# Layer-0 attention heads: diagonal exponentials added on GpSimd, projection columns joined, maxima and rotations spread over the period

## The chip, the cores and the metric

One core of one Trainium2 chip runs the whole program in one launch. The metric is the device time of the program in microseconds (us). Five engines work side by side, each through its own list of instructions in order: TensorE (PE) multiplies matrices, VectorE (DVE), ScalarE (ACT) and GpSimd (POOL) work on tiles, SyncE (SP) issues the DMAs. They wait for each other only through semaphores, which are written by hand here.

## The reference

Two transformer layers over `x` of 8 batches x 512 positions x 128 features. The change touches layer 0's attention alone: 16 heads of width 8, relative positions, softmax over 512 keys.

```python
q = (xn @ Wq + bq).reshape(B, S, H, dh)          # k, v alike; B=8, S=512, H=16, dh=8
p = (pe @ Wp).reshape(S, H, dh)                  # pe: sines and cosines of the position
content = jnp.einsum('bihd,bjhd->bhij', q + u_bias, k)
pos = _relative_shift(jnp.einsum('bihd,jhd->bhij', q + v_bias, p))
attn = jax.nn.softmax((content + pos) * scale, axis=-1)
head = jnp.einsum('bhij,bjhd->bihd', attn, v)
```

The rest of the program (projections before it, a mixture of experts behind it, a second layer) is the same in both kernels, but for three weight loads.

## The kernel before

**Groups and periods.** The stage works on 32 groups (NG): one batch x 4 heads (GH) each. Each engine has a function for it (h0_t for PE, h0_v for DVE, h0_g for POOL, h0_a for ACT, h0_sp for SP), with a `period(g)` in which the exponentials of group g are made while the preparations of groups g+1, g+2 and g+3 run. Periods 0 to 5 are written out, then a loop of 6 periods runs three times, then the rest is written out.

**What PE does in a period.** 16 places s = 0 to 15 (key block jb = s // 4, head h = s % 4). At each place stands an `exp_unit`: scores of 128 keys x 512 queries of one head into one of three exp banks (`exp_ring`). After every fourth one `exp_diag` makes the second form of the scores on the diagonal blocks of four heads, and ACT turns all of them into exponentials (`prob`, `prob_diag`). Ahead of the exp_unit stand the preparations, which share three other PSUM banks (the front ring):

- `max_unit`, 20 for each group: scores of which DVE takes row maxima (L1105, every fifth L1109). Two per place in places 0 to 9, for group g+1.
- `rotate`, 8 for each group (g+3): turned queries, which DVE multiplies by cosines and sines into rot_c and rot_s. One pair at each of the places 10 to 13.
- `project`, 2 for each group: pair 1 of group g+2 at place 2, pair 0 of group g+3 at place 15. POOL has added rot_c and rot_s into `a_full` before it (`add`, L1170). Each ends with two matmuls of one column (L959) into an extra bank.
- `turn` (g+1) at place 11: turns the maxima into rows.
- `values`: exponentials times values into out_bank0, at places 2 (the last block of group g-1), 6, 10 and 14 (blocks 0 to 2 of g). It multiplies `prob` (L1031) and then `prob_diag` (L1034), and waits for h0_cut.

The front ring is filled in the order of a list, FRONT; each entry takes the bank of the entry three before it and waits until that one has been read. The list has 31 entries, so its last and its first entry share a bank.

**What the others do.** DVE takes the front banks in the same order. ACT makes exponentials in order; before place 3 it copies the projection of pair 1 out (`evict`, L1240 and L1241), at place 5 the finished output of group g-1, at the end of the period the projection of pair 0. POOL does, in this order: `cut(g-1, 3)`, `split_pair` of pair 0 and of pair 1 of group g+2 (each a cast and a subtraction, L1180 and L1182), `cut(g, 0)`, `cut(g, 1)`, two `add`, `cut(g, 2)`, two `add`. A `cut` zeroes one triangle of the diagonal block in `prob` (L1190) and the other in `prob_diag` (L1197). SP issues the loads, `assemble(g+2)` (8 DMAs that need both splits), `load_rot(g+4)`, `send_max(g+1)` (5 DMAs that need DVE's negated maxima). Names in the trace are those of the banks' first tenants: exp, expdiag and max for the front and the exp ring, maxdiag for out_bank0, outsum for the extra bank; kx, qx and kt are the assembled operands.

Of the kernel before, what the change touches and what calls it, by code (L numbers as in the profile page):

```python
# [30 lines left out]
ALU = mybir.AluOpType  # L31
# [3 lines left out]
P = 128  # L35
# [37 lines left out]
def build(nc, a, out):  # L73
    with ExitStack() as ctx:
# [46 lines left out]
        w1w = sb("w1w", [P, 4 * P])  # L121
# [5 lines left out]
        up1_w = sb("up1_w", [P, HID])  # L127
        down1_w = sb("down1_w", [P, HC, D])
# [27 lines left out]
        def barrier(eng, k):  # L156
# [35 lines left out]
                       (w1w[:, :], a["w1w"]), (rows[:, :], a["rows"]), (wmod[:, :, :], a["wmod"]),  # L192
# [147 lines left out]
        a_full = [hsb(f"a_full{i}", [P, S]) for i in range(GH)]  # L340
        a_f32 = hsb("a_f32", [P, 2, 2, HALF + 1])
        a_hi, a_lo = hsb("a_hi", [P, 2, 2, HALF + 1], BF16), hsb("a_lo", [P, 2, 2, HALF + 1], BF16)
        prob = [hsb(f"prob{i}", [P, GH, S]) for i in range(2)]
        prob_diag = [hsb(f"prob_diag{i}", [P, GH, P]) for i in range(2)]
# [9 lines left out]

        xt = sb("xt", [P, S])
# [114 lines left out]
        def elements(t, stages):  # L470

            if isinstance(t, int):
# [24 lines left out]
                     (up1_w[:, :], a["up1_w"]), (down1_w[:, :, :], a["down1_w"]),  # L497
# [207 lines left out]
        def proj_t(pe):  # L705
# [59 lines left out]
            for t in range(B, B + PROJ_STAGES - 1):  # L765
# [20 lines left out]
        h0_cut, h0_pv_done, h0_copied = Count("h0_cut"), Count("h0_pv_done"), Count("h0_copied")  # L786
# [16 lines left out]
        def front_place(kind, off, u):  # L803

            return FRONT_AT[(kind, off, u)] % RING

        def earlier_tenant(at):

            if at >= RING:
# [7 lines left out]
                 + [("rot", 2, u) for u in range(N_ROT)] + [("proj", 2, 0)])  # L817
        OFF = {("proj", 0): 3, ("proj", 1): 2}
# [10 lines left out]
        def front_free(pe, g, kind, off, u):  # L829

            index = front_place(kind, off, u)
            if isinstance(g, int) and g < 0:
                def place(x):
                    return front_place(x[0], {"max": 1, "turn": 1, "rot": 3}.get(x[0], OFF.get((x[0], x[2]))), x[2])

                before = [x for x in START[:START.index((kind, g + off, u))] if place(x) == index]
                if not before:
                    return front_bank[index]
                was, n, was_u = before[-1]
            else:  # L840
                at, back = earlier_tenant(FRONT_AT[(kind, off, u)])
                while isinstance(g, int) and g - back + FRONT[at][1] >= NG:
                    at, more = earlier_tenant(at)
                    back += more
                was, n, was_u = FRONT[at][0], g - back + FRONT[at][1], FRONT[at][2]
            if was == "max":
                pe.wait_ge(h0_max_used.sem, h0_max_used.at(N_MAX * n + was_u + 1))
            elif was == "rot":
                pe.wait_ge(h0_rot_used.sem, h0_rot_used.at(N_ROT * n + was_u + 1))
            elif was == "proj":  # L850
                pe.wait_ge(h0_proj_used.sem, h0_proj_used.at(2 * n + was_u + 1))
            else:
                pe.wait_ge(h0_negated.sem, h0_negated.at(n + 1))
            return front_bank[index]
# [5 lines left out]
        def h0_sp(sp):  # L860
# [40 lines left out]
            def group(g, k, par, first=False, ahead=4):  # L901
                if ahead >= 2:
# [5 lines left out]
                if ahead >= 2:  # L908
# [3 lines left out]
                if ahead >= 1:  # L912
                    send_max(g + 1, h0_next(k, 1))
# [17 lines left out]
            for g in range(GROUP_LOOP * GROUP_ROUNDS, NG):  # L931
                group(g, g % K_BUFS, g % 2, ahead=min(4, NG - 1 - g))
# [4 lines left out]
        def h0_t(pe):  # L937
            def rotate(g, off, par, times, h):
                n = g + off
                for x in range(2):  # L940
                    dst = front_free(pe, g, "rot", 3, 2 * h + x)
                    if h == 0 and x == 0:
                        pe.wait_ge(h0_rot_loaded[par].sem, h0_rot_loaded[par].at(32 * (times + 1)))
                    nc.tensor.matmul(dst[:, :], wps[par][:, HEADS[h], x * P:(x + 1) * P], qvs[par][:, HEADS[h], :],
                                     start=True, stop=True).then_inc(h0_rot_ready.sem, 1)

            def project(g, off, pair):
                n = g + off
                dst = front_free(pe, g, "proj", off, pair)
                pe.wait_ge(h0_added.sem, h0_added.at(GH * n + 2 * pair + 2))  # L950
                pe.wait_ge(h0_proj_used.sem, h0_proj_used.at(2 * n + pair))
                for x in range(2):
                    rows, src = slice(KM * x, KM * x + KM), a_full[2 * pair + x]
                    for f in range(2):
                        nc.tensor.matmul(dst[rows, f * HALF:(f + 1) * HALF], proj_w[:, f * KM:(f + 1) * KM],
                                         src[:, f * HALF:(f + 1) * HALF], start=(f == 0), stop=True, skip_group_check=True)
                for x in range(2):
                    rows, src = slice(KM * x, KM * x + KM), a_full[2 * pair + x]
                    mm = nc.tensor.matmul(extra_bank[rows, 0:1], proj_w[:, 0:KM], src[:, HALF:HALF + 1],  # L959
                                          start=True, stop=True, skip_group_check=True)  # L960
# [1598 lines left out]
```

## Time and profile before

| | |
|---|---|
| time, median of 3 runs | 2766.31 us (2765.8 to 2772.0) |
| the profiled execution | 2769.06 us, span 2767.3 us |
| PE busy | 2000.3 us, 72% of the span |
| DVE busy | 1863.1 us, 67% |
| ACT busy | 1134.2 us, 41% |
| POOL busy | 886.1 us, 32% |
| granted TensorE clock, mean | 0.869 |

Stages in the trace: set-up and projections to about 350 us, the heads of layer 0 with their start-up to about 1290 us, the mixture of experts to about 2100 us, layer 1's heads from about 2170 to 2540 us, then the end. Busy times are sums of one execution; idle time of an engine that is not waited for costs nothing. A matmul's recorded length overlaps the next one's; what a unit of PE's work costs is read from start to start.

### The profile page before, as it was taken

Reading aid. Unit: us, or ns where it says so; the run is one execution under the profiler, and the core shown is the slowest. Engines: PE = TensorE matmul, PEld = TensorE weight load, DVE = VectorE, ACT = ScalarE, POOL = GpSimd, SP = SyncE. Lnnn points to the kernel's source line nnn. Section 1 sums busy time; section 2 is a strip of 40 time slices with the busy share of each in tenths; the row PEclk is TensorE's granted clock in tenths of the full one; section 3 lists DMA queues with packets and bytes.
Section 4 is the critical chain, followed back from the end, with each engine's and each line's share of the span. In section 5 each row is a group of like instructions: output and inputs, shape, how many; then the busy total and the mean of one; then the engine's idle time right before and its main releaser. Section 6 shows DMA issues by size and latency. Waiting matters only on the chain. (4 is left out here: it accounts for less than half of the span.)

```text
span 2767.3 us, 46360 instructions
## 1 busy us (share of the span) xinstructions
PE 2000.3 (72%) x13717; PEld 1024.1 (37%) x13850; DVE 1863.1 (67%) x3898; ACT 1134.2 (41%) x2115; POOL 886.1 (32%) x973
## 2 busy tenths in 40 slices
PE   2645059898898889895687777787773688886666
PEld 1322025555555555553233333233331333332222
DVE  2645367676666666662689889888885777775763
ACT  1322004444444444444344353444441465554344
POOL 1343034545444454541244454445443000000000
PEclk9666559999999999998798888988896799998788
DMA  4343254555455455551111121122111333332120
GB/s 171 118 159 140 80 98 99 103 108 103 87 110 99 102 106 103 108 100 43 52 56 37 57 93 38 65 83 83 39 70 53 79 81 80 74 79 69 60 69 23
DMA packets 159957, 233.75 MB, mean 84 GB/s; under 512 B 21708, under 2 KB 97366, under 8 KB 158358
## 3 DMA queue, kind: packets, MB, share of 16 engines
q1 hardware_dynamic: 159766, 231.45, 33.0%
q8 instruction: 90, 1.47, 0.2%
q14 instruction: 101, 0.83, 0.1%
HBM read 121.31 MB, written 76.20 MB: 71 GB/s over the span
## 5 line engine op out<-in xcount | busy, mean ns | idle before, releaser
L1105 DVE CUSTOM_DVE_ANT_0 junk<-exp,mask_main 128x512 bf16<-128x512 f32 x320 | 212.9, 687 | 248.2 <-PE exp L974 246.9
L1258 ACT ACTIVATE prob<-max 128x512 f32<-128x512 f32 x320 | 187.4, 597 | 283.5 <-PE max L997 283.4
L1634 POOL TENSOR_TENSOR hid_lo<-hid,hid_hi 128x512 bf16<-128x512 f32 x160 | 206.5, 1293 | 212.4 <-DVE hid_hi L1515 212.4
L1518 DVE TENSOR_TENSOR hid_lo<-hid,hid_hi 128x512 bf16<-128x512 f32 x160 | 242.4, 1515 | 5.5
L1751 PE MATMUL max<-hid_hi,down_hi 128*128 128x512 bf16 x302 | 139.5, 462 | 123.9 <-POOL hid_lo L1634 123.5
L1170 POOL TENSOR_TENSOR a_full<-rot_c,rot_s 128x512 f32<-128x512 f32 x128 | 161.0, 1266 | 201.1 <-DVE rot_s L1093 188.9
L995 PE MATMUL max<-kx,tx 128*128 128x128 bf16 (+1 forms) x1184 | 215.9, 243 | 3.3
L997 PE MATMUL max<-qx,kt 113*128 113x128 bf16 (+1 forms) x1184 | 217.3, 242 | 0.0
L1515 DVE CAST hid_hi<-hid 128x512 bf16<-128x512 f32 x320 | 188.9, 628 | 19.5 <-ACT hid L1676 18.9
L1258 ACT ACTIVATE prob<-expdiag 128x512 f32<-128x512 f32 x192 | 115.3, 600 | 188.8 <-PE expdiag L997 184.6
L424 ACT ACTIVATE ln_squared<-ln_centered 128x512 f32<-128x512 f32 x48 | 30.2, 630 | 391.9 <-DVE ln_centered L441 391.9
L2012 DVE CUSTOM_DVE_ANT_0 junk_h<-max,mask_main 128x256 bf16<-128x256 f32 (+3 forms) x352 | 159.9, 482 | 28.3 <-issue 18.4
L1676 ACT ACTIVATE hid<-exp,up_b 128x512 f32<-128x512 f32 x160 | 103.7, 686 | 167.7 <-PE exp L1727 167.4
L1752 PE MATMUL max<-hid_hi,down_lo 128*128 128x512 bf16 x313 | 141.8, 453 | 23.8 <-POOL hid_lo L1634 23.4
L2073 ACT ACTIVATE prob_h<-expdiag 128x512 f32<-128x512 f32 (+3 forms) x256 | 112.1, 439 | 102.6 <-PE expdiag L1957 102.2
L1031 PE MATMUL maxdiag<-prob,val 128*32 128x512 f32 x1024 | 137.9, 611 | 21.7 <-POOL prob_diag L1197 21.3
L1642 POOL TENSOR_TENSOR moe<-moe,term 128x512 f32<-128x512 f32 x64 | 86.7, 1355 | 207.5 <-DVE term L1532 198.2
L1190 POOL TENSOR_SCALAR_AFFINE_SELECT prob<-prob 128x512 f32<-128x512 f32 x128 | 81.1, 633 | 212.6 <-ACT prob L1258 212.6
L1753 PE MATMUL max<-hid_lo,down_hi 128*128 128x512 bf16 x318 | 144.7, 455 | 1.5 <-issue 1.5
L2073 ACT ACTIVATE prob_h<-exp 128x512 f32<-128x512 f32 (+3 forms) x256 | 101.9, 435 | 97.6 <-PE exp L1957 94.0
L1937 PE MATMUL max<-k_h,q_h 96*128 96x256 bf16 (+3 forms) x352 | 90.7, 317 | 66.7 <-DMA val_h<-vx_d 43.4
L971 PE MATMUL exp<-kt,qx 112*128 112x384 bf16 (+2 forms) x320 | 100.3, 314 | 47.9 <-ACT a_f L1241 36.0
(318 smaller groups left out, 5246.9 us busy)
## 6 DMA issues: line engine op xcount, KB each, us to landing
kt<-ks_d SPq DMA_DIRECT2D x32, 576.0 KB, 8.3
vx_d<-vx SPq DMA_DIRECT2D x16, 1024.0 KB, 4.9
qx<-a_hi SPq DMA_DIRECT2D x128, 128.0 KB, 4.2
o_d<-out_sb SPq DMA_DIRECT2D x64, 256.0 KB, 2.1
w_all<-w_d SPq DMA_DIRECT2D x8, 2048.0 KB, 7.3
qs_d<-part_q SPq DMA_DIRECT2D x96, 128.0 KB
ks_d<-part_k SPq DMA_DIRECT2D x96, 128.0 KB
qx<-qs_d SPq DMA_DIRECT2D x32, 384.0 KB, 5.1
```

The costliest lines, as they stand in the source:

```text
L995: nc.tensor.matmul(dst[:, cols], tx[:, c0:c0 + P], kx[k][:, h, f, a0:a1], start=start, stop=False, skip_group_check=True)
L997: return nc.tensor.matmul(dst[:, cols], kt3[k][0:MAX_ROW + 1, (UP if up else LOW)[f], h, j0:j0 + P], qx[k][0:MAX_ROW + 1, up, h, i_lo:i_hi ...
L1105: ve.tensor_tensor_reduce(out=junk[ring][:, :], in0=src[:, :], in1=mask_main[:, ib, :], scale=1.0, scalar=-3.0e38, op0=ALU.add, op1=ALU.ma ...
L1170: eng.tensor_tensor(a_full[h][:, :], rot_c[h % 2][:, :], rot_s[h % 2][:, :], ALU.add).then_inc(h0_added.sem, 1)
L1258: nc.scalar.activation(prob[jb % 2][:, h, :], exp_ring[((GH + 1) * jb + h) % 3][:, :], ACT.Exp, scale=SCALE).then_inc(h0_exp_used.sem, 1)
L1515: ve.tensor_copy(hid_hi[i % 2][:, c, :], hid[i % 2][:, c, :]).then_inc(hid_split_v.sem, 1)
L1518: ve.tensor_tensor(hid_lo[i % 2][:, c, :], hid[i % 2][:, c, :], hid_hi[i % 2][:, c, :], ALU.subtract).then_inc(hid_split_v.sem, 1)
L1634: nc.gpsimd.tensor_tensor(hid_lo[i % 2][:, c, :], hid[i % 2][:, c, :], hid_hi[i % 2][:, c, :], ALU.subtract).then_inc(hid_split_g.sem, 1)
L1752: nc.tensor.matmul(out_ap, w_lo, hi, start=False, stop=False)
L1753: mm = nc.tensor.matmul(out_ap, w_hi, lo, start=False, stop=(c == HC - 1 and i != 0))
L2012: ve.tensor_tensor_reduce(out=junk_h1[m % MAX_BANKS][:, 0:w], in0=src[:, 0:w], in1=mask_main[:, NB - 1, S - w:S], scale=1.0, scalar=-3.0e3 ...
L2073: nc.scalar.activation(prob_h1[jb][:, h, :], exp_ring1[u % EXP_BANKS][:, jb * P:S], ACT.Exp, scale=SCALE).then_inc(h1_exp_used.sem, 1)
```

## The change

The diff, cut to its core. Besides it, every function takes the group number itself (`n`) instead of an offset, and the layer-1 weights w1w, up1_w and down1_w, which shared no memory with the heads' buffers before, now do, and are loaded at the start of the stage behind the heads instead of at the start of the program.

```diff
-        FRONT = ([("max", 1, u) for u in range(6)] + [("proj", 2, 1)] + [("max", 1, u) for u in range(6, N_MAX)]
-                 + [("rot", 3, 0), ("rot", 3, 1), ("turn", 1, 0)] + [("rot", 3, u) for u in range(2, N_ROT)]
-                 + [("proj", 3, 0)])
+        LATE = 5
+        MAX_IN = [(5, 6), (7,), (8, 9), (10,), (11, 12), (13,), (14,), (15, 16), (17,), (18,), (19,), (), (), (0, 1), (2,), (3, 4)]
+        ROT_IN = {0: 6, 1: 7, 5: 0, 6: 1, 8: 2, 9: 3, 11: 4, 12: 5}
+        PROJ_IN = {4: 1, 12: 0}
+        TURN_IN = 12
+        OFF = {**{("max", u): 2 if u < LATE else 1 for u in range(N_MAX)}, **{("rot", u): 2 if u > 5 else 3 for u in range(N_ROT)},
+               ("proj", 0): 3, ("proj", 1): 2, ("turn", 0): 1}
```

SP, the order in its period:

```diff
-                if ahead >= 4:
-                    load_rot(g + 4, par)
-                if ahead >= 1:
+                if ahead(g, 1):
                     send_max(g + 1, h0_next(k, 1))
+                if ahead(g, 4):
+                    load_rot(g + 4, par)
```

PE, the extra column of a projection:

```diff
-                for x in range(2):
-                    rows, src = slice(KM * x, KM * x + KM), a_full[2 * pair + x]
-                    mm = nc.tensor.matmul(extra_bank[rows, 0:1], proj_w[:, 0:KM], src[:, HALF:HALF + 1],
-                                          start=True, stop=True, skip_group_check=True)
+                if pair:
+
+                    for x in range(2):
+                        mm = nc.tensor.matmul(extra_bank[KM * x:KM * x + KM, 0:2], proj_w[:, 0:KM], a_full[:, x:GH:2, HALF],
+                                              start=True, stop=True, skip_group_check=True)
```

PE, the values and their places:

```diff
-                for h in range(GH):
-                    mm = nc.tensor.matmul(out_bank0[32 * h:32 * h + 32, jb * P:(jb + 1) * P], val[par][:, jb, h, :],
-                                          prob_diag[jb % 2][:, h, :], start=False, stop=(jb == NB - 1), skip_group_check=True)
...
-                    if s == 2 and not first:
+                    if s == 3 and not first:
-                    if s % GH == 2 and s > GH:
+                    if s % GH == 3 and s > GH:
```

POOL, add, split_pair, cut and period:

```diff
-                q.wait_ge(h0_proj_ready.sem, h0_proj_ready.at(2 * (n - 1) + h // 2 + 1))
+                q.wait_ge(h0_proj_ready.sem, h0_proj_ready.at(2 * n))
...
-                due = at(q, h0_proj_used, 2 * n + pair + 1)
+                due = at(q, h0_proj_used, 2 * n + 2)
...
-                                  ).then_inc(h0_cut.sem, 1)
+                                  ).then_inc(h0_cleared.sem, 1)
+                q.wait_ge(h0_cleared.sem, h0_cleared.at(NB * g + jb + 1))
+                eng.tensor_tensor(blk, blk, dia, ALU.add).then_inc(h0_cut.sem, 1)
...
+                    add(g + 2, 3)
 
                     split_pair(g + 2, h0_next(k, 1), k_times + (k + 1) // K_BUFS + 1, 0)
                     split_pair(g + 2, h0_next(k, 1), k_times + (k + 1) // K_BUFS + 1, 1)
-                cut(g, 0)
-                cut(g, 1)
-                if ahead >= 3:
+                cut(g, k, 0)
+                if ahead(g, 3):
                     add(g + 3, 0)
+                cut(g, k, 1)
```

ACT, its period:

```diff
-                    if s == 3 and ahead >= 2:
-                        evict(g, 2, 1)
-                    if s == 5 and not first:
+                    if s == 5 and ahead(g, 2):
+                        evict(g + 2, 1)
+                    if s == 6 and not first:
                         out(g - 1)
+                    if s == 13 and ahead(g, 3):
+                        evict(g + 3, 0)
                     if h == 0:
-                        act.wait_ge(h0_pv_done.sem, h0_pv_done.at(NB * g + jb - 1))
+                        act.wait_ge(h0_pv_done.sem, h0_pv_done.at(NB * g + jb - 2))
...
+                        act.wait_ge(h0_cut.sem, h0_cut.at(NB * g + jb))
```

`MAX_IN[s]`, `ROT_IN`, `PROJ_IN` and `TURN_IN` say which unit stands at which place. There are three `prob` tiles instead of two, and one `prob_diag` instead of two. `evict` copies the extra column once, for both pairs, with pair 1. DVE follows the same lists.

Where things stand now, on the two engines that wait for each other. **POOL, from the splits of group g+2 to the first cut of group g**, before (L826 only holds waits, L1181 and L1180 are the split, L1190 and L1197 the cut):

```order
L826 ISA [waits h0_built2]
L1180 CAST a_hi<-a_f 128x514 [waits h0_proj_used,h0_init]
L1181 ISA
L1182 TENSOR_TENSOR a_lo<-a_f,a_hi 128x514 [waits h0_split]
L826 ISA
L1180 CAST a_hi<-a_f 128x514 [waits h0_proj_used,h0_init]
L1181 REGISTER_ALU
L1182 TENSOR_TENSOR a_lo<-a_f,a_hi 128x514 [waits h0_split]
L826 ISA
L1190 AFFINE_SELECT prob<-prob 128x4x128 [waits h0_exp_used,h0_init]
L826 ISA
L1197 AFFINE_SELECT prob_diag<-prob_diag 128x512 [waits h0_exp_used,h0_init]
```

and after:

```order
L1193 ISA
L1194 TENSOR_TENSOR a_lo<-a_f,a_hi 128x514 [waits h0_split]
L835 ISA
L1192 CAST a_hi<-a_f 128x514 [waits h0_proj_used,h0_init]
L1193 REGISTER_ALU
L1194 TENSOR_TENSOR a_lo<-a_f,a_hi 128x514 [waits h0_split]
L835 ISA
L1204 AFFINE_SELECT prob<-prob 128x4x128 [waits h0_exp_used,h0_init]
L835 ISA
L1211 AFFINE_SELECT prob_diag<-prob_diag 128x512 [waits h0_exp_used,h0_init]
L1213 ISA
L1214 TENSOR_TENSOR prob<-prob,prob_diag 128x4x128 [waits h0_cleared]
```

The addition (L1214) has come behind the cut, and h0_cut is signalled by it; the cast of pair 0 now waits for both evictions, which its row does not tell.

**PE, at the end of a place with values**, the last rows of the exponential ahead of it and the values themselves, before:

```order
L995 MATMUL max<-kx,tx 128x128
L997 MATMUL max<-qx,kt_0 128x128
L1031 MATMUL maxdiag<-prob,val 32x512 [waits h0_cut]
L1031 MATMUL maxdiag<-prob,val 32x512 x3
L1034 MATMUL maxdiag<-prob_diag,val 32x128 x4
```

and after, where an exp_diag stands ahead of it and the first maximum of the next place behind it:

```order
L1004 MATMUL max<-kx,tx 128x128
L1006 MATMUL max<-qx,kt_1 128x128
L1040 MATMUL maxdiag<-prob,val 32x512 [waits h0_cut]
L1040 MATMUL maxdiag<-prob,val 32x512 x3
L981 MATMUL exp<-kt_2,qx 128x128 [waits h0_max_used]
```

The four matmuls on prob_diag are gone, and the wait for h0_cut stands one place later.

## Rows read from the trace of the kernel before

**Rows 1.** Instructions of tile out_sb: one copy for each group, first and last start.

```profile
L1246 ACT COPY out_sb<-maxdiag x32: 580/580/585, 445.3 to 1289.7; 128x512 f32<-128x512 f32 x32
```

**Rows 2.** Windows: length, busy of PE, PEld, DVE, ACT, POOL, clock, DMA share, GB/s.

```profile
600.00:700.00 100.00, 89.30 (x928) 57.62 (x937) 65.95 (x168) 46.89 (x92) 46.46 (x67) 1.00 0.52 101
...
722.95:757.63 34.68, 29.22 (x261) 17.25 (x262) 18.59 (x48) 12.76 (x26) 13.44 (x20) 0.85 0.44 86
694.90:722.95 28.05, 24.96 (x261) 15.85 (x262) 18.58 (x48) 12.85 (x27) 13.38 (x19) 1.00 0.52 104
```

**Rows 3.** Groups by form, 600 to 1100 us: busy, mean ns, idle before and releaser.

```profile
L1170 POOL TENSOR_TENSOR a_full<-rot_c,rot_s 128x512 f32<-128x512 f32 x68 | 85.5, 1266 | 68.4 <-DVE rot_s L1093 68.4
```

**Rows 4.** Waits, 600 to 1100 us: who for whom, total, times, longest.

```profile
PE exp L971 <- ACT a_f L1241: 21.3, 16, 1.5
...
PE maxdiag L1031 <- POOL prob_diag L1197: 11.0, 17, 0.7
```

**Rows 5.** Timeline of PE in one period: start, length, instruction, idle before.

```profile
713.53 0.23 PE L971 MATMUL exp<-kt,qx 112*128 112x128 bf16 x1 [1.44 <-ACT a_f L1241]
...
713.97 0.27 PE L995 MATMUL expdiag<-kx,tx 128*128 128x256 bf16 x1
...
714.42 0.33 PE L971 MATMUL expdiag<-kt,qx 112*128 112x384 bf16 x1
...
716.93 1.09 PE L955 MATMUL exp<-a_full,proj_w 128*64 128x256 f32 x8 [0.40 <-DVE row_max L1105]
...
718.01 0.28 PE L995 MATMUL max<-kx,tx 128*128 128x256 bf16 x1
...
724.41 1.06 PE L1031 MATMUL maxdiag<-prob,val 128*32 128x512 f32 x8
725.30 0.40 PE L1034 MATMUL maxdiag<-prob_diag,val 128*32 128x128 f32 x8
725.63 0.40 PE L979 MATMUL exp<-kt,qx 112*128 112x128 bf16 x4
```

**Rows 6.** Timeline of ACT, POOL and DVE in the same period.

```profile
719.62 0.18 ACT L1241 COPY a_f<-outsum 128x1 f32<-128x1 f32 x1
...
719.94 0.61 POOL L1180 CAST a_hi<-a_f 128x514 bf16<-128x514 f32 x1 [4.49 <-ACT a_f L1241]
720.63 1.16 POOL L1182 TENSOR_TENSOR a_lo<-a_f,a_hi 128x514 bf16<-128x514 f32 x1
721.75 0.63 POOL L1190 TENSOR_SCALAR_AFFINE_SELECT prob<-prob 128x512 f32<-128x512 f32 x1
722.33 0.63 POOL L1197 TENSOR_SCALAR_AFFINE_SELECT prob_diag<-prob_diag 128x512 f32<-128x512 f32 x1
...
714.76 0.69 DVE L1105 CUSTOM_DVE_ANT_0 junk<-exp,mask_main 128x512 bf16<-128x512 f32 x1
...
715.38 0.69 DVE L1105 CUSTOM_DVE_ANT_0 junk<-expdiag,mask_main 128x512 bf16<-128x512 f32 x1
```

**Rows 7.** Timeline of SP, an assembly in start-up; and landing times of line L887.

```profile
389.82 0.49 SPq L882 DMA_DIRECT2D kx<-a_hi  x1
...
393.64 1.28 SPq L887 DMA_DIRECT2D qx<-a_hi  x2
...
DMA to landing us min/median/max: 2.4/4.2/7.7
```

**Rows 8.** Timeline of PE, and windows as in Rows 2: idle time and the clock behind it.

```profile
742.75 0.23 PE L971 MATMUL exp<-kt,qx 112*128 112x128 bf16 x1 [2.60 <-issue]
...
744.00:754.00 10.00, 8.15 (x36) 3.87 (x40) 3.48 (x11) 2.22 (x5) 0.19 (x1) 0.50 0.37 52
...
2401.53 0.70 PE L1937 MATMUL max<-k_h,q_h 96*128 96x512 bf16 x2 [1.88 <-DVE row_max L2012]
...
2403.00:2409.00 6.00, 5.70 (x23) 1.81 (x22) 3.56 (x16) 2.70 (x6) 0.00 (x0) 0.50 0.18 55
...
917.80:920.80 3.00, 2.40 (x13) 1.51 (x12) 2.35 (x9) 1.07 (x2) 0.00 (x0) 0.53 1.02 142
```

More of the change, by code:

```diff
@@ L339, in build @@
         rot_c, rot_s = [[hsb(f"rot_{x}{i}", [P, S]) for i in range(2)] for x in "cs"]
[L340 removed]
+        a_full = hsb("a_full", [P, GH, S])
         a_f32 = hsb("a_f32", [P, 2, 2, HALF + 1])
         a_hi, a_lo = hsb("a_hi", [P, 2, 2, HALF + 1], BF16), hsb("a_lo", [P, 2, 2, HALF + 1], BF16)
[L343 to L344 removed]
+        prob = [hsb(f"prob{i}", [P, GH, S]) for i in range(3)]
+        prob_diag = hsb("prob_diag", [P, GH, P])
         row_max, row_max_diag = hsb("row_max", [P, GH, NB]), hsb("row_max_diag", [P, GH, NB])
@@ L899, in store, with group @@
                 sp.dma_start(one(o_d, n).rearrange("r h n -> h r n"), out_sb[:, :]).then_inc(h0_out_stored.sem, 16)
-            def group(g, k, par, first=False, ahead=4):
-                if ahead >= 2:
+            def group(g, k, par, first=False):
+                if ahead(g, 2):
                     load_qk(g + 2, h0_next(k, 2))
@@ L931, in h0_sp @@
             for g in range(GROUP_LOOP * GROUP_ROUNDS, NG):
-                group(g, g % K_BUFS, g % 2, ahead=min(4, NG - 1 - g))
+                group(g, g % K_BUFS, g % 2)
             store(NG - 1)
@@ L1118, in negate, with period @@
                 v.wait_ge(h0_neg_sent.sem, h0_neg_sent.at(SENT * n))
-                ve.tensor_scalar(neg_max[:, :], front_bank[front_place("turn", 1, 0)][:, :], -1.0, None,
+                ve.tensor_scalar(neg_max[:, :], front_bank[front_place("turn", 0)][:, :], -1.0, None,
                                  ALU.mult).then_inc(h0_negated.sem, 1)
-            def period(g, ahead=4):
-                if ahead >= 1:
-                    maxima(g + 1)
-                if ahead >= 3:
-                    rotation(g + 3, 0)
-                if ahead >= 1:
-                    negate(g + 1)
-                if ahead >= 3:
-                    for h in range(1, GH):
-                        rotation(g + 3, h)
+            def period(g):
+                for s in range(NB * GH):
+                    for u in MAX_IN[s]:
+                        if ahead(g, OFF[("max", u)]):
+                            maximum(g + OFF[("max", u)], u)
+                            if u == N_MAX - 1:
+                                pad(g + 1)
+                    if s == TURN_IN and ahead(g, 1):
+                        negate(g + 1)
+                    if s in ROT_IN and ahead(g, OFF[("rot", ROT_IN[s])]):
+                        rotation(g + OFF[("rot", ROT_IN[s])], ROT_IN[s])
             ve.memset(max_pad[:, :, :], 0.0).then_inc(h0_init, 1)
@@ L1150, in h0_v @@
             for n in range(3):
-                for h in range(GH):
-                    rotation(n, h)
+                for u in range(N_ROT if n < 2 else 6):
+                    rotation(n, u)
                 if n == 1:
-                    maxima(0)
+                    for u in range(N_MAX):
+                        maximum(0, u)
+                    pad(0)
                     negate(0)
+            for u in range(LATE):
+                maximum(1, u)
             for g in range(GROUP_LOOP):
@@ L1161, in h0_v @@
             for g in range(GROUP_LOOP * GROUP_ROUNDS, NG):
-                period(g, ahead=min(4, NG - 1 - g))
+                period(g)
         def h0_g(q):
@@ L1182, in split_pair, with cut @@
                 eng.tensor_tensor(lo, src, hi, ALU.subtract).then_inc(h0_split.sem, 1)
-            def cut(g, jb):
+            def cut(g, k, jb):
                 j0 = jb * P
+                tile = prob[(k + jb) % 3]
                 due = at(q, h0_exp_used, N_EXP * g + (GH + 1) * jb + GH)
```

265 lines of the change are left out of this document (135 added, 130 removed).

## The prediction

> **What bounds the kernel now.** I read the copies of the finished output first, one for each group: 32 in 844.4 us [rows 1]. The windows give one ordinary period as 28.05 us and 89% of such time as PE busy [rows 2]; DVE has 66%, ACT and POOL 47%. So PE's list sets the pace and its holes are what can be won: some 3 us of a period. The waits name two: 16 of about 1.3 us behind ACT's eviction of a projection, where the first maximum of a period takes the bank of the last projection, and 17 of 0.65 us behind POOL's cut [rows 4]. Two periods of the 32 take 34.68 us instead [rows 2, 8]: at the loop's jump PE sits idle for 2.60 us, and the granted clock is 0.50 for the ten microseconds behind it.
>
> PE's units, start to start [rows 5]: an exponential unit 0.45 us (713.97 to 714.42; a diagonal one has as many columns, 0.45), a maximum 0.22 (two from 713.53 to 713.97; a fifth one, with its mask, 0.45), a rotation 0.22, a projection 1.08 (716.93 to 718.01), values 1.22 (724.41 to 725.63), of which the part on prob_diag takes 0.33.
>
> **What is taken away.** Four value parts of 0.33 us, and the single columns of one projection, some 0.2 us: 1.5 us of PE in a period. Both large waits of PE go by place: the last unit of the list is now a maximum, so the first one waits for DVE and not for ACT. PE's own work falls to about 22.6 us a period. If nothing else came late, that would be the pace.
>
> **What is added on POOL.** Per period four additions of a 128x512 tile into `prob`. The nearest row is the addition into a_full, same size and type, 1.27 us [rows 3]; with 0.08 us for the wait on its own triangle (the hole between cast and subtraction, 719.94 + 0.61 to 720.63) 1.35 us. Bounds: not below 0.6 us, the length of a cut of as many elements, nor above 1.5. POOL's sum goes from 13.4 to 18.8 us of 28, so it is not the bound by its sum. Its order is what matters. The Trainium skill (GPSIMD Engine Reference, section Engine selection) advises VectorE for an elementwise addition and calls GpSimd about twice as slow; the rows agree (0.69 us for DVE's two-input form beside 1.27), and by it the chain below would be 0.6 us shorter with the addition on DVE, too little to change the sign.
>
> **The chain that decides: projection, eviction, two splits, first cut, values.** Take the start of pair 1's projection as zero. Before, POOL starts the split at 719.94, 3.0 us after 716.93, since ACT first makes the exponential behind the projection [rows 5, 6]. One split takes 1.81 us (to 721.75), the cut 1.21 us: ready at 6.0. PE gets to values of block 0 at 7.5 (724.41). Cover of 1.45 us, no wait.
>
> After: the extra column of both pairs comes with pair 1, so both splits stand behind this eviction. 3.0 + 1.81 + 1.84 + 1.21 + 1.35 = 9.2 us, plus 0.06 to PE: **9.3 us**. And PE has less to do meanwhile: the projection moved from place 2 to 4, the values only from 6 to 7. From P1: 1.08, four exponential units and a diagonal one 2.25, four maxima of which one is a fifth 1.1, two rotations 0.44: 4.9 us; the fourteenth maximum needs the projection's bank, which ACT gives back at 2.9 (719.80 of before) where PE would be at 2.4, 0.5 more. PE stands before the values at 5.4 and waits **3.8 us in every period** from 0 to 29. ACT's next diagonal exponential waits for the same cut, but only 0.6 us of it follows and it is in time.
>
> From there to the next projection PE has no such hole. Fifteen exponential units 6.8, thirteen maxima and three fifth ones 4.2, six rotations 1.3, turn 0.2, projection 0.9, four values 4.0 (0.89 and a switch of 0.1 each): 17.4 us. The ring of three front banks adds to it: DVE takes 0.61 us for one unit (the mean of 687 ns overlaps the next), and places 0 to 2 hand it seven in 3.2 us, with the two of place 15 before: I count 0.35 us of waiting at rotation 7 and at maximum 9 each; and 0.45 at maximum 2, whose bank holds pair 0's projection until ACT has made an exponential and evicted it. In all 1.2. Period without any change of the clock: 9.3 + 17.4 + 1.2 = **27.9 us**, as before. The 4.4 us that PE's list gives are spent in one wait.
>
> **The clock.** In the period at the jump, a hole of 2.60 us is followed by ten microseconds at 0.50, the lower of the two levels, 1.2 GHz; in layer 1's heads a hole of 1.88 us is enough, with 0.50 from 2403 to 2409 and PE busy all along; while the hole of 1.44 us, which comes in ordinary periods, leaves it at 1.00 [rows 2, 5, 8]. The new hole of 3.8 us is longer than both that brought the fall, so I take it that the clock falls in nearly every period. Each microsecond of PE's work at 0.50 costs half a microsecond. The shortest stretch of the rows is over 3 us (917.8 to 920.8), costing 1.7; one of over 6 us costs 3; the one of 10 us costs 5. Part of a stretch will lie in the hole itself, where it costs nothing. I take 4.6 us of work at 0.50, between the two shorter ones: **2.3 us**. Behind the hole stands nothing but PE's own work up to the next projection, so all of it counts. The Trainium skill (TensorE: Matmul & The Clock Gate, section HAM oscillation) tells of a kernel that waits in every tile and so starts each tile at the lower level; this case's rows show single falls only, no row shows one in each period.
>
> **Moved work that I cost at nothing.** SP: assemble can start at 6.8. Its eight DMAs took 4.5 us to issue in start-up (389.82 to 394.3) and the last lands in 2.4 to 7.7, 4.2 in the median [rows 7]: operands of g+2 at 14 to 18. The first maximum of g+2 now stands at place 13 of period g and not in the next period: 9.3 + 7.7 = 17.0, or 19.3 with the slower clock. Cover is 0 to 5 us where it was a whole period's; worst case 1.0 us. send_max: DVE has the negated row about 1.2 us after the turn, five issues take 3.1, landing 2.1 or more: 6.4 after the turn, and PE needs it 6.7 after it (SP's load_rot now stands behind, before it stood ahead). 0.3 us of cover; without it perhaps 0.5 us a period. Third prob buffer: frees ACT earlier, and nobody waited there. Weights: w1w is one issue less ahead of the set-up's wait, some 0.5 us won; its load and two others now run under DVE's clearing at the start of the next stage. The last two periods have no splits and so no hole; PE's saving there is about 2.6 us, the addition behind the last cut costs 1.35.
>
> **The sum.** 30 periods with the hole: 30 x (27.9 - 28.0 + 2.3) = +66 us. The two periods at the jump have paid for a fall already: -5. End and start: -2. So +59 us on 2766.3: **2825 us**. The profiled execution took 2769 and would take 59 more; medians move alike.
>
> **Rivals.**
> - The fall is rare, or comes in the hole and is over behind it. Then 30 x (-0.1) - 2: **2761 us**, no change. For it: no row shows a hole that repeats each 28 us. Against: in the rows a hole of half the length, 1.88 us, is enough for a fall [rows 8].
> - The cover holds: the first cut is ready when PE comes, because splits or eviction are quicker than I count. Faster: PE's 22.6 + 1.2 = 23.8 us, 30 x (-4.2) = -126: **2640 us**. It decides at 5.4 us behind the projection's start; the chain is 9.3, and three of its five terms are read from rows of the same engine and tile. A hole cut to about 1.4 us gives some 2690.
> - The clock stays low for ten microseconds each time, since the work behind the hole has small holes of its own (ring, f32 switch) as at 744 to 754. 30 x 4.9 - 12: **2901 us**.
> - SP comes late for the maxima or the negated rows: 0.5 to 1.5 us a period on top, **2855 us**.
>
> The point at which the change pays is a chain of under 5.4 + 4 us without a fall; its own arithmetic stands right at it.
>
> **Chances.** The forecast (fall of 1.7 to 3.4 us in most periods, 2807 to 2858 us) 0.60; SP late 0.08; long falls 0.08; no fall 0.12; cover holds or nearly 0.12. A measurement tells 0.3%, 8 us, from no change. Faster by more: the 0.12 and a little of the no-fall case, 0.14; within: 0.10; slower: 0.76. The range that holds 8 in 10 runs from the no-fall case with a us or two of luck per ten periods, 2755, to the SP case with a late fall, 2870; what is left out is the quick cases and the long falls.
>
> **What would show it.** Right: PE waits for POOL's addition (L1214) at the values some 30 times, about 3.8 us each; POOL's first split starts 3.0 us behind the projection, its second follows without a hole, and POOL goes on through cut and addition; granted clock of the stage well under 1.00, about 0.9; periods near 30 us; values' matmuls on prob_diag gone; no wait of PE for ACT's a_f of more than 0.5 us. Wrong: periods of 24 us (cover held), clock 1.00 with periods of 28 (no fall), waits of PE for qx DMAs (SP), or an addition on POOL far from 1.27 us.

## The result and the profile after

| | before | after |
|---|---|---|
| time, median of 4 runs of each | 2766.06 us (2763.5 to 2772.0) | 2856.76 us (2850.1 to 2861.1) |
| ratio, with its 95% interval | | 1.0323 [1.0292, 1.0353] |
| span of the profiled execution | 2767.3 us | 2859.3 us |
| granted TensorE clock, mean | 0.869 | 0.848 |

The kernel became 3.2% slower; the forecast was 2825 us, slower too. The first look goes to the copies of the finished output, whose row answers to [rows 1]:

```profile
L1264 ACT COPY out_sb<-maxdiag x32: 580/620/621, 453.3 to 1377.1; 128x512 f32<-128x512 f32 x32
```

The 92.0 us between the two spans lie in four parts. The first copy comes at 453.3 instead of 445.3 (+8.0). From it to the copy of the last period but three, 28 periods, the copies take 867.1 us instead of 791.1 (+76.0). The last three distances take 56.65 instead of 53.24 (+3.4), and all that is behind them 1482.2 instead of 1477.6 (+4.6). Of the 28 periods the two at the loop's jump are as long as before (34.46 and 34.16); the other 26 have a mean of 30.71 us, from 30.28 to 31.27, where they had 27.76.

The windows of the kernel after (length, busy of PE, PEld, DVE, ACT, POOL, clock, DMA share, GB/s), beside [rows 2]:

```profile
600.00:700.00 100.00, 85.67 (x747) 51.11 (x747) 62.27 (x153) 42.90 (x82) 57.72 (x72) 0.93 0.46 92
700.00:800.00 100.00, 80.75 (x689) 48.23 (x688) 58.57 (x144) 39.91 (x74) 59.07 (x75) 0.91 0.45 91
```

PE was busy 89% of the time at 1.00 and is now busy 86% at 0.93: it has fewer instructions to do, a hole to sit in, and a slower clock for part of what it does. The waits of the kernel after, 600 to 1100 us (who for whom, total, times, longest), beside [rows 4]:

```profile
POOL a_hi L1192 <- ACT a_f L1258: 78.2, 16, 5.6
...
PE maxdiag L1040 <- POOL prob L1214: 58.0, 16, 3.8
ACT prob_diag L1283 <- POOL prob L1214: 54.4, 16, 3.4
```

PE's wait behind ACT's a_f (21.3 us in 16) has gone, and one for POOL's addition has come: 58.0 / 16 = 3.6 us in every period. ACT waits for the same addition with its next diagonal exponential, but it is busy only 43 us in 100 and is not late for PE. One period on its engines' timelines (start, length, instruction, idle before), PE first, then POOL:

```profile
603.69 1.09 PE L964 MATMUL exp<-a_full,proj_w 128*64 128x256 f32 x8
604.60 0.24 PE L969 MATMUL outsum<-a_full,proj_w 128*64 128x2 f32 x4
...
613.11 1.06 PE L1040 MATMUL maxdiag<-prob,val 128*32 128x512 f32 x8 [3.68 <-POOL prob L1214]
614.11 0.39 PE L981 MATMUL expdiag<-kt,qx 112*128 112x384 bf16 x1
...
614.39 0.63 PE L954 MATMUL exp<-qvs,wps 96*128 96x512 bf16 x1
614.82 0.42 PE L1004 MATMUL max<-kx,tx 128*128 128x256 bf16 x1
```

```profile
606.71 0.61 POOL L1192 CAST a_hi<-a_f 128x514 bf16<-128x514 f32 x1 [4.71 <-ACT a_f L1258]
607.40 1.16 POOL L1194 TENSOR_TENSOR a_lo<-a_f,a_hi 128x514 bf16<-128x514 f32 x1
608.51 0.61 POOL L1192 CAST a_hi<-a_f 128x514 bf16<-128x514 f32 x1
609.20 1.16 POOL L1194 TENSOR_TENSOR a_lo<-a_f,a_hi 128x514 bf16<-128x514 f32 x1
610.31 0.63 POOL L1204 TENSOR_SCALAR_AFFINE_SELECT prob<-prob 128x512 f32<-128x512 f32 x1
610.90 0.63 POOL L1211 TENSOR_SCALAR_AFFINE_SELECT prob_diag<-prob_diag 128x512 f32<-128x512 f32 x1
611.62 1.26 POOL L1214 TENSOR_TENSOR prob<-prob,prob_diag 128x512 f32<-128x512 f32 x1
```

This is the chain of the prediction, link by link: the split starts 3.02 us behind the projection, two splits take 3.60, the cut 1.31, the addition 1.26, and PE goes on at 9.42 us. POOL has no pause of over 0.1 us in it. The matmuls behind the hole have the length of the lower level: 0.63 us for 512 columns, where such a one takes 0.38 elsewhere. Two windows of the same period say so:

```profile
614.40:617.80 3.40, 3.40 (x18) 2.08 (x17) 2.60 (x6) 0.77 (x2) 2.18 (x4) 0.52 0.83 198
...
617.80:640.00 22.20, 21.09 (x202) 13.06 (x198) 15.89 (x39) 11.50 (x22) 11.46 (x15) 1.00 0.38 67
```

### The profile page after: what moved, and what is told of

Same layout as the page of the kernel before. It is cut to its first block and busy times, and to the rows that moved or that the text cites. A ratio compares the mean times of both kernels' runs of the same rounds, so it can differ in the third digit from the quotient of the medians.

```text
span 2859.3 us, 44440 instructions
## 1 busy us (share of the span) xinstructions
PE 2045.1 (72%) x12698; PEld 1008.9 (35%) x12698; DVE 1875.3 (66%) x3898; ACT 1138.6 (40%) x2083; POOL 1047.1 (37%) x1101
## 5 line engine op out<-in xcount | busy, mean ns | idle before, releaser
L1110 DVE CUSTOM_DVE_ANT_0 junk<-expdiag,mask_main 128x512 bf16<-128x512 f32 x192 | 132.4, 690 | 250.4 <-PE expdiag L984 226.5
L1775 PE MATMUL max<-hid_hi,down_hi 128*128 128x512 bf16 x320 | 149.9, 468 | 135.5 <-POOL hid_lo L1658 135.3
L1004 PE MATMUL max<-kx,tx 128*128 128x128 bf16 (+1 forms) x1184 | 238.4, 257 | 0.0
L1006 PE MATMUL max<-qx,kt 113*128 113x128 bf16 (+1 forms) x1184 | 236.4, 255 | 0.0
L1040 PE MATMUL maxdiag<-prob,val 128*32 128x512 f32 x1024 | 145.1, 640 | 109.8 <-POOL prob L1214 109.7
L1214 POOL TENSOR_TENSOR prob<-prob,prob_diag 128x512 f32<-128x512 f32 x128 | 161.8, 1264 | 10.7
L1776 PE MATMUL max<-hid_hi,down_lo 128*128 128x512 bf16 x320 | 148.7, 465 | 0.0
```

What stands on the lines that cost most here:

```text
L1004: nc.tensor.matmul(dst[:, cols], tx[:, c0:c0 + P], kx[k][:, h, f, a0:a1], start=start, stop=False, skip_group_check=True)
L1006: return nc.tensor.matmul(dst[:, cols], kt3[k][0:MAX_ROW + 1, (UP if up else LOW)[f], h, j0:j0 + P], qx[k][0:MAX_ROW + 1, up, h, i_lo:i_hi ...
L1110: ve.tensor_tensor_reduce(out=junk[ring][:, :], in0=src[:, :], in1=mask_main[:, ib, :], scale=1.0, scalar=-3.0e38, op0=ALU.add, op1=ALU.ma ...
L1214: eng.tensor_tensor(blk, blk, dia, ALU.add).then_inc(h0_cut.sem, 1)
```

## The experiments

Ratios are to the kernel before, measured together with the experiment (2769.2 us for experiments 1, 4, 5 and 6, 2769.6 for 7, 8 and 9, 2770.2 for 2, 3 and 10). A "fall" is a stretch at the clock's lower level, 0.50. The quoted expectations call the runs by labels: e2 is experiment 4, e5 is 8, e6 is 7. "Periods" are the 26 ordinary distances between copies of out_sb.

**1. Fill the hole.** Twelve matmuls into unused columns of the extra bank, ahead of the wait for the addition.

```diff
+                if jb == 0:
+                    for _ in range(12):
+                        nc.tensor.matmul(extra_bank[:, 8:S], identb[:, :], mask_up4[:, 8:S], start=True, stop=True, skip_group_check=True)
                 pe.wait_ge(h0_cut.sem, h0_cut.at(NB * g + jb + 1))
```

> The changed kernel with twelve matmuls of 504 columns (0.21 us each, some 2.6 us), whose results nobody reads, put on PE ahead of the wait for the first cut of each group. They lie in the hole of 3.7 us that PE has there anyway, and leave about 1.1 us of it. Theory (chain plus clock): the hole's end does not move, since it is set by eviction, splits, cut and addition, but the granted clock stays at 1.00, periods fall from 30.4 or 31.2 us to about 28.0, and the time from 2857 to some 2780 us. Rival (the clock has another cause, or costs nothing here): same time as the changed kernel, 2857 us, periods of 30 to 31. If PE's list were the bound and the hole no real slack: slower, 2857 + 32 x 2.6 = 2940 us.

Measured: 2813.6 us, 1.0146 [1.0127, 1.0165]; periods 28.85 to 29.34, mean 28.99. Its windows and its timeline of PE, the projection of pair 1 and the values behind it:

```profile
600.00:700.00 100.00, 91.75 (x798) 53.65 (x807) 64.96 (x156) 44.19 (x82) 66.31 (x83) 1.00 0.50 102
```

```profile
622.08 0.66 PE L964 MATMUL exp<-a_full,proj_w 128*64 128x256 f32 x4
...
631.41 1.06 PE L1043 MATMUL maxdiag<-prob,val 128*32 128x512 f32 x8 [1.05 <-POOL prob L1217]
...
651.00 1.09 PE L964 MATMUL exp<-a_full,proj_w 128*64 128x256 f32 x8
```

PE does more work, useless work, and the program is 43 us quicker. The useless work lies in a hole that stays; what has gone is the low clock. In the 26 ordinary periods it was 26 x (30.71 - 28.99) = 45 of the 92 us between the spans. The other half is not the clock: the same periods without a fall are still 1.23 us longer than before, 32 us, and some 15 us are at the start, at the end and behind the stage. The second fence shows the period: 9.33 us of chain, as forecast, and 19.59 us from the values to the next projection, where 18.6 were forecast. This is most of what the expectation of 2780 lacked.

**2 and 3. Fill less of it**, to see which hole brings the fall: `range(8)` and `range(4)` in the same place.

> The changed kernel with 8 idle matmuls ahead of the wait for the addition at block 0 instead of 12. Twelve took 2.55 us of the hole of 3.7 (0.21 each) and the granted clock stayed at 1.00 outside four stretches: 2813.6 us. With eight the hole is some 2.0 us, like the 1.9 us of the kernel with its columns apart (10 falls) and of the added-to-before one (2.0 us, 23 falls). Theory (the fall depends on the hole's length, from about 2 us on): 10 to 20 stretches at the lower level, 2825 to 2835. Rival (any hole after which PE has less than its full load will do, gradually): as many falls as in the changed kernel, 2850.

> The same with 4 idle matmuls: a hole of some 2.85 us. Theory: a fall in every period, as with 3.7 us, and the period's length otherwise untouched: 2857, and periods of 30 to 31 us. Rival (only holes of over 3 us bring it each time, shorter ones now and then): half of the falls, 2835.

| idle matmuls | hole, us | time, us (ratio) | ordinary periods with a fall | their mean, us |
|---|---|---|---|---|
| 12 | 0.96 to 1.16 | 2813.6 (1.0146) | 0 of 26 | 28.99 |
| 8 | 1.80 to 2.04 | 2816.8 (1.0170 [1.0153, 1.0187]) | 5 of 26 | 29.26 |
| 4 | 2.66 to 2.85 | 2844.6 (1.0272 [1.0255, 1.0289]) | 22 of 26 | 30.19 |
| 0 | 3.50 to 3.84 | 2856.8 (1.0323) | 26 of 26 | 30.71 |

Waits, 600 to 1100 us, of the two in the middle:

```profile
PE maxdiag L1043 <- POOL prob L1217: 32.6, 17, 2.0
```

```profile
PE maxdiag L1043 <- POOL prob L1217: 47.1, 17, 2.9
```

A period of these kernels is either 29.0 us long or 30.4, whatever the hole: the hole's length costs nothing of its own, since the chain ends at the same moment. A fall costs 1.45 us. In these four kernels, holes of 2 us bring it now and then, of 2.8 us mostly, of 3.6 us always, and then in 10 of the 26 periods one of twice the length (31.2 us). The forecast for eight was 10 to 20 stretches; there were 5, and the time lay 8 us below the lower end. For four, a fall in every period was expected and 22 of 26 had one.

The hole's length does not decide alone. In the other kernels below, holes of 1.7 to 2.0 us brought a fall in 4 of 26 ordinary periods (experiment 7) and holes of 2.2 to 2.5 us in 16 (experiment 5), which fits the table; but in experiment 6 holes of 2.0 us brought it in 17 of 26, where they bring 5 here. That kernel has a second hole, of 1.2 to 1.4 us behind ACT's copy, 6 us after the first. No run parts the two, so why it falls more often there stays open.

**4. The cut first.** POOL makes the first cut, with its addition, ahead of the two splits.

```diff
+                cut(g, k, 0)
+                if ahead(g, 2):
                     split_pair(g + 2, h0_next(k, 1), k_times + (k + 1) // K_BUFS + 1, 0)
                     split_pair(g + 2, h0_next(k, 1), k_times + (k + 1) // K_BUFS + 1, 1)
-                cut(g, k, 0)
```

> The changed kernel with one move on POOL: the first cut of group g ahead of the two splits of group g+2, instead of behind them. Theory: PE's wait at the first values is gone (ready some 3 us before PE comes), and the next thing that is late shows: the first maximum of g+2 at place 13 needs the assembled operands, which land 16.3 us behind the projection's start while PE is there after 13.1. So a hole of about 3 us there, on the loads of qx or kx, with falls of the clock, periods of about 29.5 us, 2820 us. Rival (the first cut's place was all there is to the loss): no new hole, periods of about 24 us, 2660 us.

Measured: 2759.8 us, 0.9965 [0.9952, 0.9979]. Better than expected by 60 us. The wait for the addition is gone; in its place (waits, 600 to 1100 us):

```profile
PE expdiag L981 <- DMA qx<-a_hi: 37.2, 19, 2.6
```

The splits have not moved. In one period (timelines of PE and POOL) the first starts 3.02 us behind the projection, as in the changed kernel, and POOL still waits for ACT's copy before it:

```profile
611.02 1.09 PE L964 MATMUL exp<-a_full,proj_w 128*64 128x256 f32 x8
...
614.04 0.61 POOL L1192 CAST a_hi<-a_f 128x514 bf16<-128x514 f32 x1 [1.63 <-ACT a_f L1258]
...
627.00 0.23 PE L981 MATMUL expdiag<-kt,qx 112*128 112x128 bf16 x1 [2.04 <-DMA qx<-a_hi]
```

What has changed is PE. Without its hole of 3.6 us it is at the first maximum of group g+2 13.9 us behind the projection, and the operands are there at 16.0: the cover of 0 to 5 us that the prediction gave the assembly is used up. Periods are 26.71 to 29.63 with a mean of 27.52. A fall begins in only 6 of the 26, with holes of 1.6 to 2.6 us, where I expected one with each.

**5. Without the addition.** The changed kernel with the cut's signal on the cleared triangle and no addition.

```diff
-                                  ).then_inc(h0_cleared.sem, 1)
-                q.wait_ge(h0_cleared.sem, h0_cleared.at(NB * g + jb + 1))
-                eng.tensor_tensor(blk, blk, dia, ALU.add).then_inc(h0_cut.sem, 1)
+                                  ).then_inc(h0_cut.sem, 1)
```

> The changed kernel without POOL's addition: the diagonal exponentials are cleared but not added, so that part is left out of the output. Takes 1.35 us out of the chain and 5.4 us a period off POOL. Theory: the hole shrinks from 3.65 to 2.3 us, which is still more than the 1.88 us that brought a fall in layer 1's heads, so the falls stay: period 1.35 us less, 2816 us. If a hole of 2.3 us let the clock stay: 2857 - 41 - 75 = 2740 us. Rival (the four additions load POOL, which is the bound by its sum): the period falls by more than 1.35, up to 5.4 us, with POOL's share as the measure, 2700 us.

Measured: 2799.7 us, 1.0098 [1.0079, 1.0116]. The hole is 2.2 to 2.5 us, shorter by the addition's 1.3; periods fall into 27.6 and 29.0 us, again 1.4 us apart (one is 30.57). Without a fall the period is 1.4 us shorter (beside 29.0 in experiment 1) and not more, so the rival of POOL's load is out. 16 of 26 periods have a fall where I expected all, hence 16 us less than the 2816 expected. Even with no addition and no matmuls on prob_diag the changed kernel, with its order and its joined columns, is slower than before.

**6. The addition alone.** The kernel before, its order untouched, with the addition and without the matmuls on prob_diag.

```diff
-                for h in range(GH):
-                    mm = nc.tensor.matmul(out_bank0[32 * h:32 * h + 32, jb * P:(jb + 1) * P], val[par][:, jb, h, :],
-                                          prob_diag[jb % 2][:, h, :], start=False, stop=(jb == NB - 1), skip_group_check=True)
...
-                                  ).then_inc(h0_cut.sem, 1)
+                                  ).then_inc(h0_cleared.sem, 1)
+                q.wait_ge(h0_cleared.sem, h0_cleared.at(NB * g + jb + 1))
+                eng.tensor_tensor(blk, blk, dia, ALU.add).then_inc(h0_cut.sem, 1)
```

> The kernel before with one part of the change alone: POOL adds the diagonal exponentials into prob (same buffers, same order as before) and PE's matmuls on prob_diag are gone. PE has 1.3 us less in a period. The first cut is ready 7.4 us behind the projection, PE there at 7.5: no wait. The cut of block 2 stands behind two additions of rotations; its wait of 0.65 us grows to about 2.2 us, as the cut is 1.35 later and PE about 0.3 to 1.0 earlier. Theory: gains and waits cancel, period 27.9 to 28.2 us, 2766 us +- 8 if the clock stays; with a hole over 1.9 us the clock falls too and the time is about 2840 us. Rival (the addition pays by itself, and the new order alone did the harm): 1.3 us less per period, 2725 us.

Measured: 2824.8 us, 1.0193 [1.0174, 1.0212]; periods 27.89 to 30.53. PE waits for the addition 2.0 us at the values of one block in each period, now and then at another's for less (waits, 600 to 1100 us):

```profile
PE maxdiag L1031 <- POOL prob L1197: 37.0, 28, 2.0
```

In the old order, too, the addition stands on the way to the values. By its length alone it costs little: the periods without a fall are 27.9 to 28.5 us but for one, near the 27.9 to 28.2 expected, beside 27.76 before. The 17 of 26 with a fall are 29.7 to 30.5. So most of the 55 us is again the clock, and the loss lies near the second of the two expected times. Each half of the change costs by itself: the order with the joined columns when it is spared the addition (5), and the addition in the old order (6).

**7. Columns apart.** The changed kernel with each projection's own column, copied and split by itself.

```diff
-                due = at(q, h0_proj_used, 2 * n + 2)
+                due = at(q, h0_proj_used, 2 * n + pair + 1)
...
```

> The changed kernel with the joining of the extra columns undone: each projection has its own column, evicted with it, and the split of pair 0 waits for its own eviction alone, at the same place in POOL's list. Theory: this split (1.84 us) then runs while PE and ACT are at pair 1's projection, the chain from the projection to the first values is 7.5 us instead of 9.3 and the hole 1.8 us instead of 3.65; PE has 0.2 us more. That alone gives 2857 - 50 = 2807 us; a hole of 1.8 us is at the edge of what let the clock fall in layer 1's heads (1.88), so falls become fewer: down to 2765 us if all go. Rival (joining is harmless, the addition alone made the chain too long): 2857 + 6 us.

Measured: 2766.3 us, 0.9991 [0.9981, 1.0000], as far from the changed kernel as before is. Pair 0 is split ahead of pair 1's projection (612.49 in this period) and not behind its eviction:

```profile
610.66 0.61 POOL L1190 CAST a_hi<-a_f 128x514 bf16<-128x514 f32 x1
...
615.50 0.61 POOL L1190 CAST a_hi<-a_f 128x514 bf16<-128x514 f32 x1 [2.99 <-ACT a_f L1255]
```

One split leaves the chain, the hole is 1.7 to 2.0 us, and 4 of the 26 ordinary periods have a fall (waits, 600 to 1100 us):

```profile
PE maxdiag L1038 <- POOL prob L1212: 32.7, 18, 1.9
```

**8 and 9. The maxima back, and both.** The cut first as in 4, and no maxima of group g+2 in period g, so that the assembly has its cover again; ACT evicts pair 0 at place 15, and POOL makes both additions into a_full behind the second cut. The two experiments do not part these moves from each other.

```diff
-        LATE = 5
-        MAX_IN = [(5, 6), (7,), (8, 9), (10,), (11, 12), (13,), (14,), (15, 16), (17,), (18,), (19,), (), (), (0, 1), (2,), (3, 4)]
-        ROT_IN = {0: 6, 1: 7, 5: 0, 6: 1, 8: 2, 9: 3, 11: 4, 12: 5}
-        PROJ_IN = {4: 1, 12: 0}
+        LATE = 0
+        MAX_IN = [(0, 1), (2, 3), (4, 5), (6, 7), (8, 9), (10, 11), (12, 13), (14, 15), (16, 17), (18,), (19,), (), (), (), (), ()]
+        ROT_IN = {0: 6, 1: 7, 8: 0, 9: 1, 10: 2, 11: 3, 12: 4, 13: 5}
+        PROJ_IN = {4: 1, 14: 0}
...
```

> The kernel with the first cut ahead of the splits (e2), and the five maxima of group g+2 taken back out of period g: all twenty of g+1 stand in places 0 to 10, two a place at first, the rotations of g+3 one a place from 8 to 13, projection of pair 0 at place 14. Theory (after the first cut the next thing late in e2 was the assembled operand, 2 us a period, because its first reader stood at place 13): its reader is now in the next period, after about 18 us, and it lands after 16.3. No hole over 1 us is left, the clock stays at 1.00, the period is PE's own 23 to 24 us and some ring waits, 24.5 to 25.5 us in all, 2680 us. Rival (POOL's order is the next bound: cuts of blocks 1 and 2 behind additions that wait for rotations): periods of 26.5 to 27.5 with waits of PE for L1214, 2740 us.

The ninth is the same with the columns apart as in 7.

> e5 with the columns apart again, as in e6: the split of pair 0 runs ahead of pair 1's eviction, so the operands are assembled 1.8 us earlier, at 0.2 us more of PE's work and one small copy more on ACT. Theory: if e5 has no wait for operands or for the negated maxima left, this gains nothing and costs 0.2 us a period, 6 us more than e5; where e5 still waits for them, it takes up to 1.8 us a period off, 50 us less.

Measured: 2729.5 us, 0.9848 [0.9832, 0.9865], and 2716.3 us, 0.9807 [0.9790, 0.9823]. Both beat the kernel before. Ordinary periods are 25.77 and 25.83 us, hardly one further than 0.1 from the mean, and none has a fall. The eighth was expected at 2680, with periods of 24.5 to 25.5; they are longer, and its two jump periods take 25 us more than two ordinary ones. Taking the columns apart costs 0.06 us a period here, where 0.2 was expected. The windows of the ninth:

```profile
600.00:700.00 100.00, 94.33 (x873) 57.45 (x880) 73.61 (x178) 50.45 (x98) 71.50 (x89) 1.00 0.56 113
```

PE is busy 94%, at 1.00. The 13 us between the two are not in the ordinary periods but at the loop's jump, which costs the eighth 38.4 us twice and the ninth 31.88 and 30.01. PE's first matmul behind the jump, in the eighth and the ninth:

```profile
732.88 0.28 PE L981 MATMUL exp<-kt,qx 112*128 112x128 bf16 x1 [11.91 <-issue]
```

```profile
723.72 0.23 PE L979 MATMUL exp<-kt,qx 112*128 112x128 bf16 x1 [3.59 <-issue]
```

No semaphore is named, and this stop has another length in each kernel (2.60 and 2.28 us before, 3.35 and 2.88 after). Why 11.9 here stays open.

**10. The addition taken out of the ninth**, matmuls on prob_diag and two buffers of each tile back:

```diff
+                for h in range(GH):
+                    mm = nc.tensor.matmul(out_bank0[32 * h:32 * h + 32, jb * P:(jb + 1) * P], val[par][:, jb, h, :],
+                                          prob_diag[jb % 2][:, h, :], start=False, stop=(jb == NB - 1), skip_group_check=True)
...
```

> The fastest arrangement so far (cut first, maxima at places 0 to 10, columns apart; 2716.3 us, periods of 25.84) with the addition taken out again: four matmuls on prob_diag in each values, two prob and two prob_diag tiles as in the kernel before. It asks what the addition itself is worth once nothing waits for it. Theory: PE's list sets the period there, so each period grows by the four value parts of 0.33 us, 1.3 us: 27.2 us, and 31 x 1.3 = 41 us in all: 2757. Rival: the small waits left in that period are POOL's and ACT's doing, and with 5.4 us less on POOL they go, which pays for half of it: 2735. Second rival: the gain of the fast arrangement came from the order alone, the addition being worth nothing: 2716.

Measured: 2742.6 us, 0.9901 [0.9884, 0.9917]; periods 26.64, 0.81 longer: four times 0.20 us, where 0.33 was expected. Its values (timeline of PE):

```profile
643.25 1.06 PE L1038 MATMUL maxdiag<-prob,val 128*32 128x512 f32 x8
644.13 0.40 PE L1041 MATMUL maxdiag<-prob_diag,val 128*32 128x128 f32 x8
644.46 0.40 PE L996 MATMUL exp<-identb,max_pad 128*128 128x128 bf16 x4
```

and those of the ninth:

```profile
641.54 1.07 PE L1038 MATMUL maxdiag<-prob,val 128*32 128x512 f32 x8
642.54 0.23 PE L979 MATMUL exp<-kt,qx 112*128 112x128 bf16 x1
```

1.21 us and 1.00: the main part takes 0.88 when the second part follows and 1.00 when a bf16 matmul does. Where nothing waits for POOL, the addition is worth 26 x 0.81 = 21 of the 26 us. Two longer jump periods (35.77 and 34.90) bring 9 more, most of it unexplained like the stop there, and the end of the stage and what is behind it give 3 back.

## Why the prediction was right, and where its sizes were off

- **The chain and the hole**: right. 9.3 us forecast, 9.42 found (9.33 in experiment 1); hole 3.8 forecast, 3.50 to 3.84 found, in every period. Experiments 4 and 7 show that it is this chain: a shorter one gives back 97 and 90 us.
- **Where the loss comes from**: half right. The forecast gave all of it to the clock, 2.3 us a period, and -0.1 to the rest. Found are 1.72 for the clock and 1.23 for the rest. The rival of 2761 us, no change if the clock stays, was wrong by itself: experiment 1 has no fall in its ordinary periods and takes 2813.6.
- **A fall in nearly every period**: right, 26 of 26. The rival without a fall is out; so is the one of ten microseconds each time.
- **What a fall costs**: mis-sized, 2.3 us forecast. One fall is 1.45 us (experiments 2 and 3), and the mean of the changed kernel 30.71 - 28.99 = 1.72, as 10 of the 26 have one of twice the length. I took 4.6 us of work at 0.50; the window shows 3.40.
- **Period without the fall**: mis-sized the other way, 27.9 forecast and 28.99 found. The missing 1.0 us lies between the values and the next projection. By the starts in the timeline of experiment 1, the projection of pair 0 takes 1.02 us (638.04 to 639.06), 1.11 with the switch ahead of it, where I had 0.9; the four values with their switches take 4.3 where I had 4.0; the pauses of the front ring add up to 1.5 (0.2, 0.4, 0.2, 0.4 and 0.3) where I had 1.2; the rest are the switch ahead of the next projection and roundings. A further 0.24 us is on the other side of the difference: I took 28.0 us for the period before, from one of 28.05, and their mean is 27.76. So the two errors cancel in part, which is luck: the fall was 0.6 us too dear, the rest 1.3 too cheap. 1.23 + 1.72 = 2.95 us a period stand against 2.2, which over the 26 ordinary periods is 20 of the 33 us between the forecast +59 and the profile's +92. The jump periods, -0.6 forecast in sum, gave -0.7.
- **The gain taken from PE's list**: the step "four value parts of 0.33 us" was too high; experiment 10 gives 0.20 each, since the 0.33 was read from the start of the second part and not from the whole. What the prediction kept for each values, 0.89 us, is 1.00 for the same reason; this is in the missing 1.0 us above.
- **Start**: wrong, +1.7 forecast (period 0's share of 2.2, less 0.5) and +8.0 found, 6 of the 33 us. The first exponential comes at 415.18 instead of 410.34. By the other kernels' first exponentials, the five late maxima and the joined columns together make 2.6 us of these 4.8 (415.18 with both, 412.59 with neither, in experiment 9); the late maxima alone give 415.28 (experiment 7), the joined columns alone 414.24 (8), so the two do not add up. The other 2.2 us stay open. The remaining 3.2 of the 8.0 us come up to the first copy and are period 0's own: in experiment 4, with no hole there, the first copy is at 448.6.
- **End**: +0.9 forecast (2.2 for period 29, less 1.3), +3.4 found; the last hole with its fall stands in the third distance from the end (26.83, before 20.96), the last two are 2.5 us shorter. The 4.6 us behind the heads were costed at nothing; the code of after gave 1477.4 there in experiment 4, and that of before 1482.4 in experiment 6, so I give them no cause.
- **SP**: right. Assembly starts 6.7 us behind the projection (forecast 6.8), and PE waits for no DMA. That its cover was thin, 0 to 5 us, showed at once in experiment 4.
- **PE's wait for ACT's a_f**: gone, as forecast; ones of 0.3 us stay.
- **Two figures off in the text**: PE's own work, 22.6 us, is 22.3 by the terms given (4.9 + 17.4), which only the rival of 2640 us uses; and the 4.4 us spent in one wait are 4.2 by that rival's own sum (28.0 - 23.8).

## What to carry to other kernels

Before joining two small pieces of work so that they are done once, look at which piece has to wait for the other: here one copied column and one matmul less pulled a whole split, 1.8 us, into the chain that ends at PE's wait, and taking it apart gave 90 us. An operation that moves to an idle engine is free only behind nobody's wait: the same addition cost 55 us in the old order, most of it through the clock, and in an order with room for it gained 26, of which 21 are in the ordinary periods. Where a hole returns in each period, its price is its length or what it does to the clock, and a run that fills the hole with useless work tells the two apart.

## What the runs showed of the hardware that I had not expected

- Useless matmuls made a program faster: 2856.8 to 2813.6 us, with nothing else changed.
- In one kernel whose hole was filled step by step, the fall of the granted clock to 0.50 goes with the hole by degrees: 0 of 26 periods at 1.1 us, 5 at 1.9, 22 at 2.8, 26 at 3.6. In another arrangement 2.0 us brought it in 17 of 26. In the ordinary periods a fall lasts 3.4 us, in ten of the changed kernel and one of the fifth's 6.8, and it starts behind the hole, in the work, or inside it.
- PE's first stop at the loop's jump, with no semaphore named, is 2.3 to 3.9 us in most of these kernels. In the sixth's there is only a wait for ACT, as in its other periods (1.71 and 1.57 us, beside 1.2 to 1.4). In the eighth it is 11.9 us twice, though its loop differs from the ninth's in little more than matmuls of one or two columns.
- A matmul group in f32 costs 0.12 us more in front of a bf16 one than in front of another f32 one.
